# Performer attention: dense query and key projections, keys held twice with every other head zeroed

**Trace summary.** How to read it: one execution, slowest core, us unless ns; L and a number is a source line. 1 busy time by engine, 2 the same in 40 slices (tenths; PEclk the granted TensorE clock), 3 DMA queues, 4 the chain that set the end, 5 groups by cost and what they waited for, 6 DMA issues and landing times. The chain is left out here.

```text
span 2594.9 us, 34470 instructions
## 1 busy us (share of the span) xinstructions
PE 2206.9 (85%) x12574; PEld 1516.8 (58%) x12574; DVE 1668.3 (64%) x4342; ACT 920.4 (35%) x1840; POOL 884.3 (34%) x529
## 2 busy tenths in 40 slices
PE   8788888998964993898996777869778989999997
PEld 3355555634644992465473444325655678888886
DVE  6799999415662125456045999360547788888886
ACT  2498898215845210135312443023110222122220
POOL 0298887004508953132102333340421111111110
PEclk9899999999987996899997888879898999999998
DMA  3121111000033662100100000020030000000000
GB/s 98 54 70 49 50 49 37 11 0 1 1 116 116 231 222 61 49 2 2 39 21 19 1 1 1 0 87 25 1 130 1 3 1 1 1 1 1 1 1 33
DMA packets 59003, 103.07 MB, mean 40 GB/s; under 512 B 8082, under 2 KB 39698, under 8 KB 57684
## 3 DMA queue, kind: packets, MB, share of 16 engines
q1 hardware_dynamic: 57300, 96.69, 11.1%
q0 software_dynamic: 1536, 4.20, 0.5%
HBM read 91.04 MB, written 9.57 MB: 39 GB/s over the span
## 5 line engine op out<-in xcount | busy, mean ns | idle before, releaser
L762 POOL TENSOR_TENSOR XT<-mamba_DU,scan_BS 128x1024 f32<-128x1024 f32 x128 | 299.2, 2360 | 148.3 <-DMA scan_BS<-mamba_rows 110.8
L891 DVE TENSOR_TENSOR_SCAN scan_H<-scan_AB,XT 128x512 f32<-128x512 f32 x256 | 296.3, 1209 | 8.1 <-POOL XT L762 4.9
L2784 PE MATMUL ex_HP<-XT,pe_DOWN 128*128 128x256 f32 x1024 | 249.3, 390 | 5.8 <-PEq L2513 5.0
L2815 PE MATMUL ex_OP<-pe_UP,ex_GH 128*128 128x256 f32 x1024 | 231.5, 380 | 0.0
L2784 PEld LDWEIGHTS ex_HP<-XT,pe_DOWN 128*128 128x128 f32 x1024 | 194.0, 194 | 31.4 <-issue 5.1
L821 ACT ACTIVATE scan_AB<-mamba_E,mamba_AA 128x510 f32<-128x510 f32 x256 | 198.7, 776 | 37.9 <-DVE scan_H L891 33.5
L776 PEld LDWEIGHTS scan_TP<-ident,scan_H 128*128 128x128 f32 x1024 | 120.1, 142 | 157.3 <-DVE scan_H L891 81.2
L2845 ACT ACTIVATE ex_GH<-ex_HP 128x512 f32<-128x512 f32 x128 | 76.5, 599 | 380.4 <-PE ex_HP L2784 345.7
L2815 PEld LDWEIGHTS ex_OP<-pe_UP,ex_GH 128*128 128x128 f32 x1024 | 194.0, 190 | 26.1
L785 PE MATMUL scan_YT<-mamba_BC,ident 128*128 128x512 f32 x384 | 198.4, 599 | 4.1 <-ACT scan_YS L837 2.3
L776 PE MATMUL scan_TP<-ident,scan_H 128*128 128x128 f32 x1024 | 147.6, 278 | 46.0 <-DVE scan_H L891 46.0
(11 more groups left out here) (452 smaller groups left out, 4553.6 us busy)
## 6 DMA issues: line engine op xcount, KB each, us to landing
moe_W<-in_L_ffn_w SPq DMA_DIRECT2D x32, 1024.0 KB, 7.5
scan_BS<-mamba_rows SPq DMA_DIRECT2D x64, 256.0 KB, 3.1
pe_DOWN<-in_L_ffn_down SPq DMA_DIRECT2D x1, 4096.0 KB, 12.3
pe_UP<-in_L_ffn_up SPq DMA_DIRECT2D x1, 4096.0 KB, 21.7
moe_dispatch<-s4t_BOTH SPq DMA_DIRECT2D x1, 2560.0 KB, 8.7
experts_XE<-moe_dispatch SPq DMA_DIRECT2D x16, 160.0 KB, 2.4
moe_answers<-experts_YE SPq DMA_DIRECT2D x16, 160.0 KB, 3.5
XT<-in_xT SPq DMA_DIRECT2D x4, 512.0 KB, 5.8
```

What stands on the lines that cost most here:

```text
L762: pool.tensor_tensor(BU[:, r % 2, cs], tokens(DU, cs, r // DS), row, ALU.mult).then_inc(bu_ready, 1)
L891: v.tensor_tensor_scan(H[:, r % 2, c], AB[:, n % 2, :], BU[:, r % 2, c], 0.0, ALU.mult, ALU.add).then_inc(h_ready, 1)
L2784: ins = pe.matmul(HP[:, n % 2, a, :], DOWN[:, k, 2 * q + a, :], XT[:, k, b * BLK:(b + 1) * BLK], start=(k == 0), stop=(k == KD - 1))
L2815: ins = pe.matmul(OP[:, m % 2, 0:D], GH[:, b % 2, j, a * P:(a + 1) * P], UP[:, j, :], start=(j == 0), stop=(j == J2 - 1))
```

**Timings so far.**

| | before |
|---|---|
| time, median of 3 (lowest to highest) | 2572.31 us (2571.13 to 2576.33) |
| the profiled execution: its own time / its span | 2596.7 us / 2594.9 us |
| TensorE matmul busy (PE) | 2206.9 us, 85% of the span |
| VectorE busy (DVE) | 1668.3 us, 64% |
| ScalarE busy (ACT) | 920.4 us, 35% |
| GpSimd busy (POOL) | 884.3 us, 34% |
| mean granted TensorE clock, whole span | 0.925 |
| the projections (`products`) | 1054.9 to 1127.3 us of the span |
| the core (`performer_core`) | 1127.3 to 1193 us of the span |

**Reference program.**

```python
x = layer_norm(inputs, ln1_scale, ln1_bias)
q = jnp.einsum('bsd,dhm->bshm', x, wq)      # 16 heads of 16
k = jnp.einsum('bsd,dhm->bshm', x, wk)
v = jnp.einsum('bsd,dhm->bshm', x, wv)
phi_q = jax.nn.relu(q) + 1e-3
phi_k = jax.nn.relu(k) + 1e-3
kv = jnp.cumsum(jnp.einsum('bshm,bshd->bshmd', phi_k, v), axis=1)
num = jnp.einsum('bshm,bshmd->bshd', phi_q, kv)
den = jnp.einsum('bshm,bshm->bsh', phi_q, jnp.cumsum(phi_k, axis=1))
attn = num / den[..., None]
```

**Patch.** Queries and keys are projected densely: 16 heads x 16 channels are two chunks of 128 rows (LQ = 2), so a 32-row tile holds two neighbouring heads. VectorE evicts keys to KB_ and queries to QT. Then ScalarE writes KT, which holds the keys twice (PAR = 2): each copy is KB_ times a per-row 0 or 1 (SIDE), so that one copy keeps the even heads and the other the odd heads. Key jobs come ahead of query jobs in each group. The core has the same 32 units and the same matmul shapes; a unit now takes every second head, and its results are written with gaps of one head.

```diff
--- before.py
+++ after.py
@@ -163,7 +163,7 @@
     return pool.tensor_tensor(x[:], x[:], row[:].rearrange("p (o d) -> p o d", o=1).to_broadcast([P, NT, D]), ALU.add)
 
 
-def products(nc, name, jobs, loads, dve_only=False, ahead=(), beside=None, evictor_needs=()):
+def products(nc, name, jobs, loads, dve_only=False, ahead=(), beside=None, evictor_needs=(), follow=None):
 
 
 
@@ -217,6 +217,9 @@
                     if not by_vector(n):
                         act.wait_ge(product_ready, n + 1)
                         evacuate(act, out, bank(n, out)).then_inc(even_read, 1)
+                    elif follow:
+                        act.wait_ge(odd_read, n + 1)
+                        follow(act, n)
 
             @block.vector
             def _(v):
@@ -1644,18 +1647,14 @@
 LPAD = 32
 LC = LH * LPAD // P
 LHC = LH // LC
+LQ = LH * LD // P
+PAR = LC // LQ
 PHI_EPS = 1e-3
 
 
 def phi_out(v, out, product):
 
     return v.tensor_scalar(out, product, 0.0, PHI_EPS, ALU.max, ALU.add)
-
-
-def phi_or_zero(eps):
-    def out_rows(v, out, product):
-        return v.tensor_scalar(out, product, 0.0, eps[:, 0:1], ALU.max, ALU.add)
-    return out_rows
 
 
 def mlp(nc, name, XT, W1, B1, HT, func, loads, base, B2, ahead):
@@ -1714,19 +1713,20 @@
         mlp_loads = Loads(nc, "pfmlp", [(W1[:], io["L1_attn_w1"].rearrange("(k p) n -> p k n", p=P)), (B1[:], io["L1_attn_b1"]),
                                         (W2[:], io["L1_attn_w2"].rearrange("(k p) n -> p k n", p=P)), (B2[:], io["L1_attn_b2"])])
         with Stage(nc, "pg") as s1:
-            QT = s1.sb("QT", [P, LC, T])
-            KT = s1.sb("KT", [P, LC, T])
+            QT = s1.sb("QT", [P, LQ, T])
+            KB_ = s1.sb("KB_", [P, LQ, T])
+            KT = s1.sb("KT", [P, PAR, LQ, T])
             VA = s1.sb("VA", [P, NT, LH, 2 * LD])
-            WQ = s1.sb("WQ", [P, KD, LC * P])
-            WK = s1.sb("WK", [P, KD, LC * P])
+            WQ = s1.sb("WQ", [P, KD, LQ * P])
+            WK = s1.sb("WK", [P, KD, LQ * P])
             WV = s1.sb("WV", [P, KD, D])
             MASK = s1.sb("MASK", [P, 3, P])
-            KEPS = s1.sb("KEPS", [P, 1])
+            SIDE = s1.sb("SIDE", [P, PAR])
             loads = Loads(nc, "pfproj", [(WQ[:], io["L1_attn_wq"].rearrange("(k p) n -> p k n", p=P)),
                      (WK[:], io["L1_attn_wk"].rearrange("(k p) n -> p k n", p=P)),
                      (WV[:], io["L1_attn_wv"].rearrange("(k p) n -> p k n", p=P)),
                      (WO[:], io["L1_attn_wo"].rearrange("(k p) n -> p k n", p=P)),
-                     (MASK[:], io["causal"]), (KEPS[:], io["L1_attn_key_eps"])])
+                     (MASK[:], io["causal"]), (SIDE[:], io["head_sides"])])
             norm_only(nc, "pfln1", X, X1, XT, ident, eps=EPS6, scale=LN[:, 0, :], bias=LN[:, 1, :],
                       loads=Loads(nc, "pfln1", [(LN[:], io["L1_attn_ln"])]), ahead=[loads])
             with s1.block() as block:
@@ -1736,16 +1736,24 @@
             jobs = []
             for g in range(T // G4):
                 tok = slice(g * G4, (g + 1) * G4)
-                for W, OUT, phi in ((WQ, QT, phi_out), (WK, KT, phi_or_zero(KEPS))):
-                    for c in range(LC):
-                        jobs.append((OUT[:, c, tok], [(W[:, k, c * P:(c + 1) * P], XT[:, k, tok]) for k in range(KD)], phi))
+                for W, OUT in ((WK, KB_), (WQ, QT)):
+                    for c in range(LQ):
+                        jobs.append((OUT[:, c, tok], [(W[:, k, c * P:(c + 1) * P], XT[:, k, tok]) for k in range(KD)], phi_out))
+
+            def both_sides(act, n):
+
+                g, c = divmod(n, 2 * LQ)
+                if g < T // G4 and c < LQ:
+                    tok = slice(g * G4, (g + 1) * G4)
+                    for side in range(PAR):
+                        act.activation(KT[:, side, c, tok], KB_[:, c, tok], ACT.Copy, scale=SIDE[:, side:side + 1])
 
             def value_out(v, out, product):
                 return v.tensor_copy(out, product.rearrange("p (h d) -> p h d", h=LH))
 
             for t in range(NT):
                 jobs.append((VA[:, t, :, 0:LD], [(XT[:, k, t * P:(t + 1) * P], WV[:, k, :]) for k in range(KD)], value_out))
-            products(nc, "pfproj", jobs, loads, dve_only=True, ahead=[mlp_loads], evictor_needs=[loads])
+            products(nc, "pfproj", jobs, loads, dve_only=True, ahead=[mlp_loads], evictor_needs=[loads], follow=both_sides)
             performer_core(nc, ident, QT, KT, VA, MASK, X1)
             turn_tiles(nc, "pfturn", X1, XT, ident)
 
@@ -1829,7 +1837,7 @@
                     if m >= 2:
                         pe.wait_ge(out_copied, m - 1)
                     for h in range(LHC):
-                        hd = c * LHC + h
+                        hd = c // PAR * LHC * PAR + h * PAR + c % PAR
                         r = slice(h * LPAD, (h + 1) * LPAD)
                         pe.matmul(OP[r, m % 2, 0:S], VA[:, 2 * b, hd, :], A[:, m % 2, h, 0:2, :], start=True, stop=False)
                         ins = pe.matmul(OP[r, m % 2, P:S], VA[:, 2 * b + 1, hd, :], A[:, m % 2, h, 2, :], start=False, stop=True)
@@ -1842,9 +1850,10 @@
                         pe.wait_ge(rest_copied, m)
                     for h in range(LHC):
                         r = slice(h * LPAD, (h + 1) * LPAD)
-                        pe.matmul(SC[:, h, 0:S], KT[r, c, b * S:b * S + P], QT[r, c, b * S:(b + 1) * S], start=True, stop=True,
+                        keys, queries = KT[r, c % PAR, c // PAR], QT[r, c // PAR]
+                        pe.matmul(SC[:, h, 0:S], keys[:, b * S:b * S + P], queries[:, b * S:(b + 1) * S], start=True, stop=True,
                                   tile_position=(h * LPAD, 0))
-                        ins = pe.matmul(SC[:, h, S:S + P], KT[r, c, b * S + P:(b + 1) * S], QT[r, c, b * S + P:(b + 1) * S], start=True, stop=True,
+                        ins = pe.matmul(SC[:, h, S:S + P], keys[:, b * S + P:(b + 1) * S], queries[:, b * S + P:(b + 1) * S], start=True, stop=True,
                                         tile_position=(h * LPAD, 0))
                     ins.then_inc(scores_ready, 1)
                     if m >= 2:
@@ -1894,7 +1903,9 @@
                     if m:
                         v.wait_ge(normed, m)
                     ch.link(v.reciprocal(RD[:], tp[:, :, :, LD]))
-                    v.tensor_tensor(AO[:, 2 * b:2 * b + 2, c * LHC * LD:(c + 1) * LHC * LD].rearrange("p a (h d) -> p a h d", h=LHC),
+                    width = LHC * PAR * LD
+                    heads = AO[:, 2 * b:2 * b + 2, c // PAR * width:(c // PAR + 1) * width].rearrange("p a (h s d) -> p a h s d", h=LHC, s=PAR)
+                    v.tensor_tensor(heads[:, :, :, c % PAR, :],
                                     tp[:, :, :, 0:LD], RD[:].rearrange("p a (h o) -> p a h o", o=1).to_broadcast([P, 2, LHC, LD]),
                                     ALU.mult).then_inc(normed, 1)
 
@@ -3055,8 +3066,8 @@
     io["spill_rows"] = (SLOTS + np.arange(T).reshape(NT, P).T).astype(np.float32)
     io["L1_attn_ln"] = columns(a["L1_attn_ln1_scale"], a["L1_attn_ln1_bias"], a["L1_attn_ln2_scale"], a["L1_attn_ln2_bias"])
     for n in ("wq", "wk"):
-        io["L1_attn_" + n] = np.pad(a["L1_attn_" + n], ((0, 0), (0, 0), (0, LPAD - LD))).reshape(D, LH * LPAD)
-    io["L1_attn_key_eps"] = np.where(np.arange(P) % LPAD < LD, PHI_EPS, 0.0).astype(np.float32)[:, None]
+        io["L1_attn_" + n] = a["L1_attn_" + n].reshape(D, LH * LD)
+    io["head_sides"] = (np.arange(P)[:, None] // LD % PAR == np.arange(PAR)).astype(np.float32)
     io["L1_attn_wv"] = a["L1_attn_wv"].reshape(D, D)
     io["L1_attn_wo"] = a["L1_attn_wo"].reshape(D, D)
     io["L1_attn_w1"] = a["L1_attn_w1"]
```

**Estimate beforehand.** The prediction took TensorE to bound both the projections and the core of the attention part. Only the 27.5 us of removed query and key products counted: 2572.3 - 27.5 = 2544.8 us, predicted as 2545 us, range 2538 to 2552.

**After the run.** The edit saved 1.0% of the run time.

| | before | after |
|---|---|---|
| time, first comparison (4 runs each) | 2571.72 us (2570.64 to 2576.33) | 2548.50 us (2544.10 to 2552.72) |
| ratio of the first comparison | | 0.9896, 95% interval 0.988 to 0.9913 |
| time, second comparison | 2576.24 us (23 runs, 2570.75 to 2581.07) | 2551.36 us (4 runs, 2544.85 to 2552.06) |
| ratio of the second comparison | | 0.989, 95% interval 0.9875 to 0.9904 |
| span of the first trace | 2594.9 us | 2543.6 us |

The kernel is faster by 23.2 us in the first comparison of medians and by 24.9 us in the second. The ratios on record are not those of the medians (these are 0.9910 and 0.9903); taken of the median of before, they stand for gains of 26.7 and 28.3 us, with intervals of 22 to 31 us and of 25 to 32 us. The spans of the two first traces differ by 51.3 us, twice that, so they can't be compared as a whole. They have to be cut at landmarks.

The account below looks back on a forecast made before the run.

Parts of the forecast that it names:

- TensorE paces the projections; 64 records x 0.43 us = 27.5 us leave the path: Projections: TensorE is busy throughout the steady stretch; removing 64 of 128 query and key records saves 27.5 us.
- Added copies on ScalarE stay off the path: Projections: 16 added copies of 128x512 cost at most 13 us on idle ScalarE; none reaches the path.
- The start at a granted clock of 0.71 and the value products, 14.0 us, stay: Projections: the slow-clock start stays, as TensorE's earlier work is unchanged; the value products keep their 14.0 us.
- The core stays, 0 to 2 us at most: Attention core: matmuls unchanged, TensorE-bound at 64.25 of 65.70 us; VectorE's gapped writes have slack; 0 expected, at most 2 us.
- The rival, half clock in the core after a shorter run of dense products: Core: half clock doubles its 64 us of TensorE work, giving 2609 us; held unlikely, chance of slower 0.01.
- Half the weight bytes save nothing, and VectorE, the evictor, was not what the projections waited for: Projections: halved weight bytes save nothing, DMA being quiet from 1064 us; VectorE waits for TensorE, 15.7 us before key evictions.
- The total, 2544.8 us: Whole kernel: 2572.3 - 27.5 = 2544.8 us, predicted as 2545 us, range 2538 to 2552; chance of faster 0.96.

**Why the prediction was right.**

The main cause of the gain is TensorE time in the projections: 64 of 128 query and key records (the profile shows a float32 matmul as two records, here of 512 columns each) left an engine that worked without a gap there, and the projections became 26.9 to 27.5 us shorter. With the queries and keys projected dense but each product summed twice, so that only the number of products was that of before, the kernel took 2576.69 us against 2576.24 us before; with the products once it took 2551.36 us.

- *TensorE paces the projections; 64 records x 0.43 us = 27.5 us leave the path.* Right. From the first product to the first score the projections took 72.4 us in both traces before, 44.9 and 45.5 us in the two after: 26.9 to 27.5 us less. With the products put back it was 71.4 us. What is left of scatter is the granted clock of the first 10 us, 0.70 to 0.85 over six traces. Without it, by an estimate, the projections take 69.7 and 69.8 us before, 42.5 us in both traces after and 69.9 us with the products put back, so the gain is 27.2 or 27.3 us. The price of a record had to be taken from the rate of the steady stretch (48.10 us for 112 loads, 0.43 us). The mean of 592 ns in the group's row would have given 38 us, since the records of successive matmuls overlap: they are 592 ns long and start 0.43 us apart. In the FP8 and Floating Point Precision page of the Trainium skill, section TensorE Precision Notes, true float32 makes four passes through the array. The trace agrees: a float32 product of 512 columns is two records, 0.86 us at granted clock 1.00, which at 2.4 GHz is 4.0 cycles a column.
- *Added copies on ScalarE stay off the path.* Right in the trace. Sixteen copies took 713 ns each and kept ScalarE busy for 10.7 us against the bound of 13 us, and the last ended before the value products began rather than during them. With the copies left out the kernel took 2548.65 us, against 2551.36 and 2548.50 us with them, so the times leave room for a microsecond or two. In the traces, the projections at full clock come to 42.3 us without the copies and 42.5 us with them.
- *The start at a granted clock of 0.71 and the value products, 14.0 us, stay.* Right: over the first 10 us the clock was 0.73 and 0.74 before, 0.76 and 0.70 after, and the value products kept TensorE busy for 14.0 us in all.
- *The core stays, 0 to 2 us at most.* Right: 65.1 or 65.2 us in the traces before and after, with 291 ns for a result write with and without gaps.
- *The rival, half clock in the core after a shorter run of dense products.* It did not come about. The granted clock of the core was 1.00 in every trace, though the query and key products ahead of it took only half as long.
- *Half the weight bytes save nothing, and VectorE, the evictor, was not what the projections waited for.* Right: with bytes and evictions halved but the products and their loads of the stationary operand put back, the ratio to the kernel before was 0.9999.
- *The total, 2544.8 us.* It was 3.7 us too low for the first median, 2548.50 us, which is inside the range of 2538 to 2552. The second median, 2551.36 us, is inside by 0.6 us only; with the 2576.24 us of before that go with it, the sum would have been 2548.7 us. The term was not mis-sized: 27.5 us lies within both intervals of the gain (22 to 31 us and 25 to 32 us), and the spans of the second traces of the two kernels differ by 2577.1 - 2549.1 = 28.0 us, of which the projections make 26.9. What the point did not allow for is scatter outside the change, of the size of what is missing. The changed kernel's times lie near 2545 or near 2552 us; between its two traced executions, 4.9 us came from one stretch of the next part, whose first 25 matmul records took 14.0 us at granted clock 1.00 in one and 18.9 us at 0.72 in the other. The kernel before scattered too, with a median of 2571.72 us in four runs and 2576.24 us in 23. Neither of its two traces has the shorter form of that stretch, so why it scatters is open, and so is what parts the untraced times of the changed kernel.

**What to carry to other kernels.**

Zero padding in the weights, put there to fit heads into 32-row tiles, was paid in full by the dense projections ahead of the tiles: with 16 of 32 rows empty, half of the query and key products was wasted, on the engine that set the pace. Where another engine is idle beside it, project densely and mask afterwards, by a copy of one operand (here 10.7 us on ScalarE, off the path, for some 27 us of TensorE). Price a saved matmul by the steady rate of its stretch, not by the mean of its record, and before two whole traces are compared, cut them at landmarks and compare the pieces: here nearly half of the 51 us between them had nothing to do with the change. Where two lengths of one stretch differ by a microsecond, look at the granted clock of its start before looking for a cause in the change.

**What was unexpected.**

- The profiled execution of the kernel before had 17.1 us of TensorE idle between small products in the expert part that a second trace of the same kernel does not have (0.9 us). The profile calls it "issue" and shows no cause; it was not settled here.
- The same 16 products of a later stretch took 611 ns or 801 ns each in two executions of one kernel. The start of that stretch was granted a clock of 1.00 in one and 0.72 in the other and took 14.0 or 18.9 us, which moved the end by about 5 us. This is a fifth of the effect under study, and the four runs a side of the first comparison were few to size it.
- VectorE's eviction of 128x512 took 752 ns with the added constant read per row and 692 ns with it as an immediate. This was off the path and gave nothing.
